# 32-row score tiles in a linear attention, and three fp32r products in place of fp32 ones in a 4-bit quantised feed-forward stage

### Which function is being tuned?

```python
x = x + 0.5 * L0_ffn(layernorm(x)); x = x + L0_attn(layernorm(x)); x = x + 0.5 * L0_ffn(layernorm(x))
x = x + 0.5 * L1_ffn(layernorm(x)); x = x + L1_attn(layernorm(x)); x = x + 0.5 * L1_ffn(layernorm(x))

def L0_attn(x):                    # 16 heads of 16
    q, k, v = elu(x @ Wq.T) + 1, elu(x @ Wk.T) + 1, x @ Wv.T      # each split in heads
    kv_cumsum, k_cumsum = cumsum(k outer v, along rows), cumsum(k, along rows)
    out = einsum('blhd,blhde->blhe', q, kv_cumsum)
    denom = clip(einsum('blhd,blhd->blh', q, k_cumsum), 1e-6)
    return (out / denom) @ Wo.T

def fp4(x):                        # blocks of 16 along the last axis
    scale = max(max(abs(xb)) / 6, 1e-12)
    return sign(xb) * GRID[searchsorted(MID, abs(xb / scale))] * scale   # GRID 0 .5 1 1.5 2 3 4 6
def L1_ffn(x):                     # 256 -> 704 -> 256, all weights quantised too
    lin = lambda x, w: fp4(x) @ fp4(w).T
    return lin(silu(lin(x, w_gate)) * lin(x, w_up), w_down)
```

### What does the change do?

In `attn0` the heads are taken two at a time: a score matmul uses 32 rows of k and q (two heads), set at its own row position of TensorE, so eight matmuls of 256 columns replace four of 512. Their outputs alternate between two PSUM banks. VectorE masks one bank; ScalarE copies the other to SBUF and GpSimd masks it there in place. The spread copy of q shrinks from eight heads to two. GpSimd ends a weight chunk half a tile later than VectorE began it, and the list of weight steps is laid out anew.

In `ffn1` each fp32 product becomes three fp32r products (high by high and low weights, low by high), with the activations and weights split into a high and a low fp32r part. The low part of an activation is made by subtracting its high part in PSUM with a matmul against a negative identity; GpSimd makes the low weights at the start of the stage. Normalising x moves from VectorE to ScalarE, and a quantisation has six VectorE steps where it had seven: ScalarE takes the absolute value (`QuantiseFour`), VectorE then rounds with one fewer operation. The product of gate and up now stands after eight of the quantisation steps, where it stood after eleven. The hidden tile is padded from 704 to 768 columns.

```diff
+class QuantiseFour(Quantise):
+
+
+
+    def events(self, n, scaled, magnitude):
+        self.number, self.scaled, self.magnitude = n, scaled, magnitude
+        return self
+
+    def vector(self, e, step):
+        if step < 3:
+            super().vector(e, step)
+        if step == 3:
+            e.wait_ge(*self.at)
+            e.scalar_tensor_tensor(out=blocks(self.y), in0=blocks(self.src), scalar=BELOW,
+                                   in1=self.spread(self.rs), op0=ALU.mult, op1=ALU.mult).then_inc(*self.scaled.up)
+        if step == 4:
+            e.wait_ge(*self.magnitude(self.number + 1))
+            e.tensor_scalar(self.c, self.c, 1.5, STEP, ALU.max, ALU.mult).then_inc(*dv.up())
+            self.at = dv.now()
+        if step == 5:
+            e.wait_ge(*self.at)
+            e.tensor_tensor(self.r, self.y, self.c, ALU.add).then_inc(*self.summed.up)
+
+    def scalar(self, e):
+        e.wait_ge(*self.scaled(self.number + 1))
+        e.activation(self.c, self.y, ACT.Abs).then_inc(*self.magnitude.up)
...
-        QE, AT = ring(scope, "aqe", [P, KD, HPP, P], 2), ring(scope, "aat", [P, NH, P], 2)
+        QE, AT = ring(scope, "aqe", [P, KD, 2, P], 2), ring(scope, "aat", [P, NH, P], 2)
...
+                    e.wait_ge(*at_vec(2 * t + 2))
+                    e.wait_ge(*at_pool(2 * t + 2))
...
-                def scores(t, q):
-                    k, h0 = q * 4 // HPP, q * 4 % HPP
-                    n = 4 * t + q
-                    e.wait_ge(*qe_ok(KD * t + KD))
-                    if n < 2:
-                        e.wait_ge(*w_lo(3 + n))
+                def scores(t, half):
+
+                    j = 2 * t + half
+                    e.wait_ge(*qe_ok(t + 1))
+                    if j:
+                        e.wait_ge(*at_vec(j))
+                        e.wait_ge(*at_act(j))
                     else:
-                        e.wait_ge(*at_ok(n - 1))
-                    e.matmul(pat[n % 2], QT[t % 3][:, KD + k, :],
-                             QE[t % 2][:, k, h0:h0 + 4, :].rearrange("p h n -> p (h n)"), start=True,
-                             stop=True).then_inc(*sc_ok.up)
+                        e.wait_ge(*w_lo(4))
+                    for k in range(KD):
+                        for i in range(2):
+                            rows = slice(32 * (2 * half + i), 32 * (2 * half + i + 1))
+                            m = e.matmul(pat[i][:, 2 * k * P:2 * (k + 1) * P], QT[t % 3][rows, KD + k, :],
+                                         QE[t % 2][rows, k, :, :].rearrange("p i n -> p (i n)"),
+                                         start=(k == 0), stop=(k == KD - 1), skip_group_check=True,
+                                         tile_position=(32 * (2 * half + i), 0))
+                            if k == KD - 1:
+                                m.then_inc(*sc_ok.up)
...
+                def copy_scores(t, half):
+                    j = 2 * t + half
+                    e.wait_ge(*sc_ok(2 * j + 2))
+                    if t >= 2:
+                        e.wait_ge(*po_ok(t - 1))
+                    e.activation(four(AT[t % 2], 2 * half + 1),
+                                 pat[1].rearrange("p (k i n) -> p k i n", k=KD, i=2),
+                                 ACT.Copy).then_inc(*at_act.up)
...
+                    e.tensor_tensor(four(AT[t % 2], 2 * half), pat[0].rearrange("p (k i n) -> p k i n", k=KD, i=2),
+                                    causal[:].unsqueeze(1).unsqueeze(1).to_broadcast([P, KD, 2, P]),
+                                    ALU.mult).then_inc(*at_vec.up)
...
+                    if i is None or not quantised_at(i - 1):
+                        return
+                    a, c = quantised_at(i - 1)
...
+                def mask_odd(t, half):
+                    part = four(AT[t % 2], 2 * half + 1)
+                    e.wait_ge(*at_act(2 * t + half + 1))
+                    e.tensor_tensor(part, part, causal[:].unsqueeze(1).unsqueeze(1).to_broadcast([P, KD, 2, P]),
+                                    ALU.mult).then_inc(*at_pool.up)
...
-                        for k in range(KD):
-                            e.tensor_tensor(QE[t % 2][:, k], hmask[:],
-                                            QT[t % 3][:, k, :].unsqueeze(1).to_broadcast([P, HPP, P]),
-                                            ALU.mult).then_inc(*qe_ok.up)
+                        e.tensor_tensor(QE[t % 2][:], QT[t % 3][:, 0:KD, :].unsqueeze(2).to_broadcast([P, KD, 2, P]),
+                                        pmask[:].unsqueeze(1).to_broadcast([P, KD, 2, P]),
+                                        ALU.mult).then_inc(*qe_ok.up)
...
+        wg, wu, wd = ([sb(f"f{n}_{p}{tag}", shape, F32R, scope) for p in ("hi", "lo")]
+                      for n, shape in (("wg", [P, KD, H1]), ("wu", [P, KD, H1]), ("wd", [P, C1, D])))
...
-            xs = [("x", i) for i in range(-1, 7)] if t + AHEAD < T else []
-            hs = [("h", i) for i in range(7)] if 1 <= t <= T else []
+            xs = [("x", i) for i in range(6)] if t + AHEAD < T else []
+            hs = [("h", i) for i in range(6)] if 1 <= t <= T else []
...
+                def left_x(t):
+
+                    e.wait_ge(*xhi(t + 1))
+                    e.matmul(px[:, 0:D], nident[:], XT[t % 2][0][:], start=False, stop=True,
+                             skip_group_check=True).then_inc(*xleft.up)
+
                 def product(t, ps, w):
+                    xh, xl = XT[t % 2]
                     for j in range(2):
                         for k in range(KD):
-                            m = e.matmul(ps[:, j, 0:HW], XT[t % 2][:, k * P:(k + 1) * P],
-                                         w[:, k, j * HW:(j + 1) * HW], start=(k == 0), stop=(k == KD - 1))
+                            for i in range(2):
+                                e.matmul(ps[:, j, 0:HW], xh[:, k * P:(k + 1) * P],
+                                         w[i][:, k, j * HW:(j + 1) * HW], start=(k == i == 0), stop=False)
+                    e.wait_ge(*xlo(t + 1))
+                    for j in range(2):
+                        for k in range(KD):
+                            m = e.matmul(ps[:, j, 0:HW], xl[:, k * P:(k + 1) * P],
+                                         w[0][:, k, j * HW:(j + 1) * HW], start=False, stop=(k == KD - 1))
                     return m
...
+                def left_h(t):
+                    e.wait_ge(*hhi(t + 1))
+                    hh = HT[t % 2][0]
+                    e.matmul(phf[:, 0:GW], nident[:], hh[:, 0:GW], start=False, stop=True, skip_group_check=True)
+                    e.matmul(phf[:, GW:W1], nident[:], hh[:, GW:W1], start=False, stop=True,
+                             skip_group_check=True).then_inc(*hleft.up)
+
+                def down_high(t):
+                    if t:
+                        e.wait_ge(*u_ok(t))
+                    for c in range(C1):
+                        for i in range(2):
+                            e.matmul(po[:, 0:D], HT[t % 2][0][:, c * P:(c + 1) * P], wd[i][:, c, :],
+                                     start=(c == i == 0), stop=False)
+
+                def down_low(t):
+                    e.wait_ge(*hlo(t + 1))
+                    for c in range(C1):
+                        d = e.matmul(po[:, 0:D], HT[t % 2][1][:, c * P:(c + 1) * P], wd[0][:, c, :], start=False,
+                                     stop=(c == C1 - 1))
+                    d.then_inc(*down_ok.up)
...
+                        turn_h(t - LAG)
+                    if t == 0:
+                        e.wait_ge(*wlo_ok(2))
                     if t < T:
                         if t:
                             e.wait_ge(*h_ok(t))
-                        product(t, pu, wuT).then_inc(*up_ok.up)
+                        product(t, pu, wu).then_inc(*up_ok.up)
                     if t + 1 < T:
                         turn_x(t + 1)
                     if t >= LAG:
-                        m = t - LAG
-                        e.wait_ge(*ht_ok(m + 1))
-                        if m:
-                            e.wait_ge(*u_ok(m))
-                        for c in range(C1):
-                            n = P if c < C1 - 1 else R1
-                            d = e.matmul(po[:, 0:D], HT[m % 2][0:n, c, :], wdT[0:n, c, :], start=(c == 0),
-                                         stop=(c == C1 - 1))
-                        d.then_inc(*down_ok.up)
+                        left_h(t - LAG)
+                    if t == LAG:
+                        e.wait_ge(*wlo_ok(3))
+                    if t >= LAG:
+                        down_high(t - LAG)
+                    if t + 1 < T:
+                        left_x(t + 1)
+                    if t >= LAG:
+                        down_low(t - LAG)
...
+                        e.activation(HT[m % 2][0][:], phf[:, 0:W1], ACT.Copy).then_inc(*hhi.up)
+                    if t + AHEAD < T:
+                        quantise_x(t + AHEAD).scalar(e)
+                    if 1 <= t <= T:
```

(110 more changed lines are left out.)

158 lines of the change are left out of this document (91 added, 67 removed).

### Where does the old version spend its time?

One profiled execution on the slowest core, in us unless ns is written; L12 is line 12 of the kernel. 1 busy time (PEld: TensorE's weight loads), 2 busy tenths in 40 slices (PEclk: granted clock), 3 DMA queues, 4 the chain that ended last, 5 costly groups with the idle time before them and its releaser, 6 DMA issues. The chain is left out here.

```text
span 3887.4 us, 54302 instructions
## 1 busy us (share of the span) xinstructions
PE 3676.7 (95%) x20930; PEld 2193.3 (56%) x20930; DVE 2808.8 (72%) x5158; ACT 1844.8 (47%) x2480; POOL 653.3 (17%) x556
## 2 busy tenths in 40 slices
PE   6999998999799999899679999999999999998999
PEld 6888886777688888666413333333333333333666
DVE  4545545886454544899478788888888888884998
ACT  3444443222344444222216666666666666666221
POOL 4000003554400000355400000000000000000454
PEclk9999998999899999999859999999999999999999
DMA  3000001000200000000150120211020202000000
GB/s 113 1 1 1 1 1 39 1 1 1 70 1 1 1 1 1 1 1 1 39 59 9 27 32 7 28 14 21 1 34 3 32 10 25 1 1 1 6 17 22
DMA packets 39640, 61.25 MB, mean 16 GB/s; under 512 B 5284, under 2 KB 29912, under 8 KB 39384
## 3 DMA queue, kind: packets, MB, share of 16 engines
q1 hardware_dynamic: 39384, 57.78, 8.1%
HBM read 46.89 MB, written 10.88 MB: 15 GB/s over the span
## 5 line engine op out<-in xcount | busy, mean ns | idle before, releaser
L1645 DVE TENSOR_REDUCE smxp<-psum 128x1 f32<-128x512 f32 x2048 | 1282.3, 683 | 220.1 <-PE psum L1507 219.6
L1603 ACT ACTIVATE spr<-psum 128x1024 f32<-128x1024 f32 x1024 | 996.2, 1021 | 558.0 <-PE psum L1526 555.5
L1507 PE MATMUL psum<-sks,sqs 96*128 96x512 bf16 x2048 | 731.0, 392 | 33.8 <-DMA sqs<-q_parts 30.8
L1526 PE MATMUL psum<-sqs,sks 99*128 99x512 bf16 x2048 | 610.4, 380 | 0.4
L1541 PE MATMUL psum<-spr,sv 128*32 128x512 f32 x4096 | 545.6, 605 | 0.6 <-ACT spr L1603 0.6
L1507 PEld LDWEIGHTS psum<-sks,sqs 96*128 96x128 bf16 x2048 | 164.1, 97 | 612.6 <-issue 378.2
L1526 PEld LDWEIGHTS psum<-sqs,sks 99*128 99x128 bf16 x2048 | 199.6, 98 | 242.7 <-ACT spr L1603 15.2
L1714 POOL CAST smb<-smr 16x128 bf16<-16x128 f32 x32 | 8.9, 279 | 1354.3 <-DVE smr L1664 1354.3
L359 PE MATMUL psum<-w2hi_a,hsa_hi 128*128 128x256 f32 x768 | 217.4, 283 | 16.7 <-DVE hsa_lo L501 16.7
L359 PE MATMUL psum<-w2hi_b,hsb_hi 128*128 128x256 f32 x768 | 217.2, 283 | 10.3 <-DVE hsb_lo L501 10.3
L359 PE MATMUL psum<-w2lo_a,hsa_hi 128*128 128x256 f32 x768 | 217.8, 284 | 0.0
(11 more groups left out here) (290 smaller groups left out, 6751.3 us busy)
## 6 DMA issues: line engine op xcount, KB each, us to landing
sks<-q_parts SPq DMA_DIRECT2D x48, 256.0 KB, 8.9
sqs<-q_parts SPq DMA_DIRECT2D x48, 256.0 KB, 19.6
q_parts<-spart SPq DMA_DIRECT2D x16, 384.0 KB, 2.6
x<-in_L_attn_x_dram SPq DMA_DIRECT2D x8, 512.0 KB, 7.3
rawa<-in_L_ffn_w_dram SPq DMA_DIRECT2D x16, 256.0 KB
rawb<-in_L_ffn_w_dram SPq DMA_DIRECT2D x16, 256.0 KB
out_dram<-x SPq DMA_DIRECT2D x8, 512.0 KB, 2.9
rawa<-in_L_ffn_sw_dram SPq DMA_DIRECT2D x8, 256.0 KB
```

What stands on the lines that cost most here:

```text
L1507: e.matmul(bank(what), QS[n % 2][0:KR, h, q0:q0 + P], KS[n % 2][0:KR, h, jc * GW:(jc + 1) * GW], start=True, stop=True).then_inc(*pm_in.up)
L1526: m = e.matmul(st[q % 2][:, i, :], KS[n % 2][0:KM, 2 * hp + i, jt * P:(jt + 1) * P], QS[n % 2][0:KM, 2 * hp + i, ic * GW:(ic + 1) * GW], s ...
L1603: e.activation(PR[j % 2][:, 2 * hp:2 * hp + 2, :], st[hp], ACT.Exp, scale=float(DH) ** -0.5).then_inc(*exp_ok.up)
L1645: e.tensor_reduce(MXP[u % 2][:, r // IC, r % IC:r % IC + 1], bank(what), AX.X, ALU.max).then_inc(*pm_free[use[what] % 3].up)
```

### How long did it take before?

| what | value |
|---|---|
| time, median of three | 3890.41 us |
| profiled execution: its time, its span | 3889.07 us, 3887.4 us |
| busy over the span: PE, DVE, ACT, POOL | 95%, 72%, 47%, 17% |
| mean granted TensorE clock | 0.974 of full speed |

### What did the forecast say?

TensorE was taken to bound the linear attention, TensorE and VectorE together the quantised stages. 45 us from the attention and 45 us from the quantised stages (54 less weight splitting) made 90 us: 3800 us, between 3735 and 3860 us.

### Faster or slower?

The kernel now needs 1.6% less time.

The changed kernel takes 3827.65 us, median of four runs (3820.32 to 3830.56), where the kernel before takes 3889.98 us beside it: a ratio of 0.9838 (95% interval 0.9827 to 0.985), 62 us less. The profiled execution took 3830.56 us, its span is 3828.8 us, the mean granted clock 0.971.

The account below looks back on a forecast made before the run.

Parts of the forecast that it names:

- Both engines had to be relieved: Quantised stages: TensorE (40.00 of 40 us) and VectorE (39.48) are both full, at about 8.6 us a tile.
- The new loop in the quantised stage: Down product, residual, quantisation, ScalarE's absolute value, low copies, low down product: summed about 7.8 us a tile.
- TensorE's 7 us: Quantised stages: three fp32r passes for four (391 ns against 600 a record) should take TensorE to about 7 us a tile.
- 54 were forecast: Quantised stages: 0.85 us saved a tile over 64 tiles, 54 us, before about 5 us a stage for splitting weights.
- VectorE's relief: Quantised stages: VectorE loses the normalisation (758 ns) and bit operations (514 ns on hidden rows, less on x), about 1.5 us.
- The starts: Start of each quantised stage: splitting the weights costs about 5 us in each.
- The attention's term: Linear attention: net 1.4 us a tile saved over 32 tiles, 45 us.
- The saving on TensorE: Linear attention: score matmul pairs on different rows run side by side and save about 1.7 us a tile.
- The path through ScalarE and GpSimd: Linear attention: the longer path of half the scores takes back about 0.3 us; GpSimd needs about 1.2 us for 512 elements.
- The strongest case for a slower kernel: Row tiles don't overlap, the scores' path stalls TensorE 0.5 us a tile, the new loop takes 8.9 us: about 3930 us.

### Why was the prediction right in direction and range, with a gain that fell a third short of it?

**The cause of the gain.** It has two parts that add. With the attention part alone the kernel took 3861.69 us, 27 us less than before; the whole change takes 62 us off, so about 34 us come from the quantised stages. In the attention, the score matmuls of two 32-row positions run side by side: with all of a half at one position a half took 1.92 us of TensorE instead of 1.06, and the kernel 3867.05 us instead of 3827.65, which is more than the whole gain of that part. In the quantised stages, a tile fell from 8.47 to 7.87 us in the first and 7.51 us in the second because both engines that were full were relieved at once: with VectorE's seven steps and normalisation put back, the tile was at 8.45 us and the kernel at 3873.27 us; with the fp32 products put back, at 8.48 us and 3869.46 us. Both are slower than the attention part alone. The Trainium skill (TensorE: Matmul & The Clock Gate, Part 3: Packing small matmuls) has matmuls of different row groups run concurrently; the 1.92 and 1.06 us agree.

**Both engines had to be relieved: right.** The forecast read TensorE at 40.00 of 40 us and VectorE at 39.48, and took the stage as bound by both. With VectorE's part put back, VectorE is full again in a stretch of the first stage (39.48 of 40 us) and TensorE is not (34.34); with the fp32 products put back, TensorE is full (40.00) and VectorE is not (35.46). Both runs are at the old pace.

**The new loop in the quantised stage: right for the first stage, its size nearly.** The forecast named a loop of down product, residual, quantisation, absolute value, low copies and low down product, at 7.8 us a tile, with TensorE below it at about 7 us. In the middle of the first stage VectorE's residual adds start 8.06 us apart, and the trace shows the loop's waits (TensorE 0.3 us a tile for ScalarE's low copy, VectorE 0.3 us for the low down product). The second stage keeps no row statistics, which stand in that loop, and is at 7.51 us, under the loop's price; there TensorE is busy 39.68 of 40 us, or 7.45 us a tile, and sets the pace. So TensorE's 7 us were too low. They do not follow from the durations that they were read from either, since three records of 391 ns last as long as two of 600; by their starts, 0.23 and 0.43 us apart in the kernel before, three fp32r records take 0.8 of the time of two fp32 ones.

The two stages gave 48 us over the steady part where 54 were forecast (a step from 8.6 to 7.8 us over 64 tiles is 51). VectorE's relief was put at 1.5 us a tile; its busy time fell from about 8.4 us a tile in both stages (39.48 and 39.83 of 40 us) to 7.7 in the first (38.22 of 40 us at 8.06 a tile) and 7.2 in the second (38.55 at 7.51). Part of the relief came back: in the first stage its scaling of the hidden rows went from 1050 to 1308 ns, and in the traced tiles it starts while a GpSimd instruction is running.

**The starts: 14 us, where 10 were set down for splitting the weights.** From the last instruction of the stage before to the first product of gate and up it is 27.6 and 34.0 us, where 20.0 and 27.6 stood. Splitting is enough for all of it: with the split kept and VectorE's part put back it is 28.3 and 36.2 us. VectorE's relief has a price of its own, which runs beside that of the split: with the fp32 products put back nothing is split, and it is still 23.5 and 33.7 us, where the attention part alone has 20.0 and 29.9. In that run the first quantisations pass through ScalarE. Profiles of the same code differ by up to 2.3 us in the second of these figures.

**The attention's term: the step that failed, by its size.** 45 us were forecast: 1.7 us a tile saved on TensorE by running two positions side by side, less 0.3 us for the longer path of half the scores through ScalarE and GpSimd. The traces have 25, the run with the attention part alone 27.

- The saving on TensorE was taken as nearly half of the score time, as if two positions cost what one does. A half of a tile's scores holds TensorE 1.06 us, not the 0.86 that half of its former 1.72 would be. From the scores of one tile to those of the next, 0.97 us is left of the 1.7: 9.15 us where 10.12 stood in tiles without a weight chunk, 10.08 where 11.05 stood in tiles with one.
- The path through ScalarE and GpSimd was priced as a delay of 0.3 us. As a delay it costs nothing in tiles without a chunk: TensorE doesn't wait there. In a tile with a chunk TensorE waits 0.55 us for VectorE's mask, and it did so before. Before, VectorE had been held up while GpSimd spread q: an operation on 16 elements took 1.03 us, and takes 0.17 now; that the wait of before came from it is read from the trace, no run tests it. Now GpSimd's new mask stands there: VectorE's addition takes 1.39 us instead of 0.43, and ends 0.27 us after the mask. So the change did not add this wait, but kept it by moving GpSimd's work onto another operation of VectorE. With the second mask of a tile cut to 16 columns, the addition was back at 0.43 us, the wait was gone, the tile with a chunk fell from 10.08 to 9.34 us, and the kernel took 3809.53 us, 18 us less. That tile is 1.71 us shorter than before, what the forecast took off for every tile; but the forecast got there by a saving on TensorE alone, and that the two numbers meet is luck.
- The three tiles in which the hidden weights' wider rows are quantised got longer, 39.9 to 41.7 us together, where the other 28 gave 26 us. With the changed kernel TensorE ran there at a granted clock as low as 0.50 of full speed, 1.2 GHz; with the short mask the clock stayed at full speed in the first two of them, and those took 20.5 us for 26.1. Why these tiles are slower than in the kernel before is not shown.

The Trainium skill (SBUF — State Buffer, SBUF: two separate sides) says that VectorE and GpSimd share a pair of ports, which one of them holds for a whole instruction while the other waits; among VectorE's operations concerned are those with two SBUF inputs. The addition has two, and the trace agrees: 1.39 us under the mask, 0.43 without. VectorE's operations with a PSUM input were not drawn out under GpSimd's instructions (0.43 us for the masked state, 0.69 us for the scores).

The strongest case for a slower kernel, in which the positions don't overlap, the scores' path stalls TensorE by 0.5 us a tile and the loop takes 8.9 us, did not come about as a whole: positions overlap, and the loop takes 8.06 us. A stall of 0.55 us is there in the tiles with a chunk, but it is not new. What the price list lacked was what two positions side by side really take, and a list of the SBUF-only instructions of VectorE that fall into the time of a GpSimd instruction, before and after: it would have pointed at the wait that the short mask removes.

### What carries over to other kernels?

Where two engines are both full, price a change only with both relieved: each half of this one, run alone, gained nothing in the stage and paid its start. When work moves to or off GpSimd, don't price it as a delay only: look at which of VectorE's SBUF-only operations run under the old instruction and under the new one, and who waits for VectorE next. A wait that is as long after a change as before can have another cause. Small contractions set side by side on TensorE's rows gain, but less than the count of positions says (1.8 for two here: 1.92 to 1.06 us).

### What did the runs show of the hardware that was not expected?

Between two row positions, the order of the program did not decide which matmuls overlap. With both matmuls of one row position ahead of both of the next, records still started in pairs (two take 0.49 us together, a first one alone 0.48), the last pair was the end of one position and the end of the other, 14 ns apart, and the kernel took 3827.76 us where the alternating order takes 3827.65. So a matmul of the second position started while one of the first, ahead of it in the program, had still to start; the traces don't say how far ahead that reaches. The Trainium skill (TensorE: Matmul & The Clock Gate, The mechanism) has matmuls start strictly in the order of the program; these pairs don't fit that, and the measurement stands.

VectorE's operation on 16 elements a partition in the quantisation of x, which takes 0.17 us in tiles of the second quantised stage, took 0.87 us a tile in the first (group mean 868 ns, 744 before the change): in a traced tile of the first it began at 1691.71 and ended at 1692.58, when GpSimd's last multiplication of the hidden rows (1691.16 to 1692.55) had ended.
